# An mLSTM block with an FP4 feed-forward on one core: inputs read straight from their tensors, two batches per transfer, and the state updated by VectorE alone

## The chip, the cores and the metric

The kernel runs on one core of one Trainium2 chip. The time is device time in microseconds, from three runs. The profile is one further execution, taken by the hardware profiler; its span runs from the first to the last instruction. Engines are named as in the profile: PE is TensorE's matmuls (PEld its weight loads), DVE is VectorE, ACT is ScalarE, POOL is GpSimd, SP is SyncE. An engine's name with a q (SPq, ACTq) is its sequencer when it issues transfers.

## The reference, cut to what matters

`x` and `ctx_1024` are (8, 1024, 512) in float32, eight heads of 64.

```python
def _L0_xattn_ref(q, k, v, igate_w, igate_b, fgate_w, fgate_b, norm_w):
    gate_in = jnp.concatenate([q, k, v], axis=-1)
    ig = jnp.transpose(gate_in @ igate_w.T + igate_b, (0, 2, 1))
    fg = jnp.transpose(gate_in @ fgate_w.T + fgate_b, (0, 2, 1))
    ...
    log_f_cum = jnp.cumsum(jax.nn.log_sigmoid(fg), axis=-1)
    log_fg_mat = log_f_cum[:, :, :, None] - log_f_cum[:, :, None, :]
    log_D = jnp.where(ltr, log_fg_mat + ig[:, :, None, :], -jnp.inf)
    max_log_D = jnp.max(log_D, axis=-1, keepdims=True)
    D = jnp.exp(log_D - max_log_D)
    qk = jnp.einsum('bhsd,bhtd->bhst', qh, kh) / jnp.sqrt(jnp.float32(dh))
    C = qk * D
    normalizer = jnp.maximum(jnp.abs(jnp.sum(C, axis=-1, keepdims=True)), jnp.exp(-max_log_D))
    h = jnp.einsum('bhst,bhtd->bhsd', C / (normalizer + EPS_BACKEND), vh)
    ...                                   # layer norm per head, times norm_w

def _L0_ffn_ref(x, w_gate, w_up, w_down):
    gate = fp4_linear(x, w_gate)          # both sides quantized to FP4 in blocks of 16
    y = fp4_linear(x, w_up)
    h = jax.nn.silu(gate) * y
    return fp4_linear(h, w_down)

x = x + _L0_xattn_ref(_layernorm(x), ctx_1024, ctx_1024, ...)
x = x + _L0_ffn_ref(_layernorm(x), w_gate, w_up, w_down)
```

## The kernel before, in words

The work is cut into 64 tiles of 128 rows. Tile `t` holds 64 tokens (chunk `t // 4`) of two batches (`2p` and `2p + 1` with `p = t % 4`), so four tiles in a row cover one chunk of all eight batches, and the tiles of one `p` follow each other in time. The attention is computed chunk by chunk: within a chunk as a masked 64x64 product per head (`D`, `mask`, `dve_C`), and across chunks through a state `St[p]`, 128 partitions x 2 batches x 4 head pairs x 65 columns, which is read by `pe_u` and then updated: old state times a decay, plus the chunk's own sum from PE (`pe_st_mm`, in PSUM). The decay is the last column of `wb`, a row of gate values broadcast over partitions. The feed-forward multiplies each tile with weights held in SBUF as pairs of float16, high and low (`pe_gu`, L592; `pe_down`, L748 to L750).

Each engine runs a program of its own: a start written out by hand (`sp_start`, `act_start` and so on) in which weights are quantized and the first tiles go through the first stages, then one turn `u` after the other (`sp_turn`, `act_turn`, `pool_turn`, `dve_turn`, `pe_turn`), in which each stage works on another tile: loads for tiles `u - 1` to `u + 1`, gates for `u - 1`, attention for `u - 6`, the feed-forward's input for `u - 7`, its first half for `u - 8`, its second half for `u - 9`, the output for `u - 10`. Waits on semaphores tie the engines together; the order on each engine is fixed by these lists.

Transfers. SyncE issues nearly all, in the order of `sp_turn` (L492): `sp_xqT` (transposed copy of the quantized x for PE), `sp_cn_in` (context rows for the attention, each 64 columns of head apart, since in the second half of the columns of each head pair the two batches lie the other way round), `sp_wb_in`, `sp_c_in` (context rows for `cT`; from tile 9 on in a block order, so that VectorE's L1746 can transpose 32x32 blocks), `sp_xh_out` and `sp_xz_in` (normalized x out to `xh_dram` and back in block order), `sp_x_in` (x for the first layer norm), `sp_rows_out` (every fourth turn), `sp_stored` (the output), `sp_x1_in` (x again, for the residual), `sp_hqT` three times and `sp_mb_in`. A load whose rows come from `x` or `ctx_1024` itself takes one transfer per batch, since the two batches of a tile are far apart in DRAM. To save that, ScalarE copies the inputs inside DRAM, tile by tile in order: `act_stage_x` (L1076, two copies) and `act_stage_c` (L1068, three copies) rewrite four tiles at a time into `x_tiles` and `c_tiles`, whose outermost dimension is the tile:

```python
for k in range(3):
    e.dma_start(c_tiles[4 * g:4 * g + 4, k * S2:(k + 1) * S2, :], src[k % 2]).then_inc(S_["c_tiles"], 16)
```

They are issued in the start for groups 2 and 3, and then once every four turns (`u % 4 == 1`) for groups 4 to 15. From tile 8 (context) and tile 12 (x) on, SyncE loads from these copies, and then one transfer brings both batches.

The state update is split in two. GpSimd (`pool_St_old`, L1214, instruction L1218) multiplies all of `St[p]` by the decay once `pe_u` has read it; VectorE (`dve_St`, L1614, instruction L1620) then adds the sum from PSUM, in one instruction per batch. `sp_wb_in` for the next tile waits for `St_old`.

On VectorE, other instructions that are spoken of below: L1425 (`dve_hn`, once per tile, right after L1542, `hinv`), L1483 (`dve_xs`), L1497 (`dve_h_lo`), L1462 (`dve_h`), L1746 (`dve_cT`).

Of the kernel before, what the change touches and what calls it, by code (L numbers as in the profile page):

```python
# [75 lines left out]
def mlstm_fp4_ffn(nc, x, ctx_in, ig_w, ig_b, fg_w, fg_b, norm_w, w_gate, w_up, w_down, out):  # L76
# [20 lines left out]
    warp_dram = nc.dram_tensor("warp_dram", [NT // 4, GR * S2], F32, kind="Internal").ap()  # L97

    x_tiles = nc.dram_tensor("x_tiles", [NT, P, E], F32, kind="Internal").ap()
    c_tiles = nc.dram_tensor("c_tiles", [NT, 3 * S2, E], F32, kind="Internal").ap()  # L100

    def tokens(dram, t, b):
        return dram[2 * t.p + b, t.chunk * S2:(t.chunk + 1) * S2, :]

    with ExitStack() as stack:
# [154 lines left out]
        def state_sum(t, b):  # L260
# [16 lines left out]
            "x_in", "c_in", "cn_in", "x_tiles", "c_tiles", "mb_in", "wb_in", "max_out", "warp_out",  # L277
# [22 lines left out]

        def x_staged(t):
            return t.first >= 12

        def c_staged(t):
            return t.first >= 8

        def x_count(t):
            return 64 + 32 * min(t.first - 3, 8) + 16 * max(t.first - 11, 0)

        def x1_count(t):  # L310
            return 32 * min(t.chunk + 1, 3) + 16 * max(t.chunk - 2, 0)

        def cn_count(t):
            return 64 * min(t.first + 1, 8) + 32 * max(t.first - 7, 0)
# [1604 lines left out]
```

## Time and profile before

| | |
|---|---|
| median of 3 runs | 2227.67 us (2225.77 to 2230.52) |
| the profiled execution | 2230.32 us |
| its span | 2228.6 us |
| instructions | 46871 |
| mean granted TensorE clock | 0.902 |
| DMA | 647726 packets, 259.86 MB, mean 117 GB/s |

A page of the profile has, in this order: the busy time and share of each engine; the span in 40 slices; the DMA queues with packets, megabytes and the time of their packets as a share of sixteen DMA engines' span; the chain that ended last; the costliest groups of instructions; and the transfers by kind, with kilobytes and the median time from issue to landing. A line such as L592 is that of the kernel printed above. A timeline row has the start and the duration in us, the engine, the line, the operation and what it writes and reads, and in brackets how long the engine stood idle before it and what released it.

### The profile page before, as it was taken

Reading aid. Unit: us, or ns where it says so; the run is one execution under the profiler, and the core shown is the slowest. Engines: PE = TensorE matmul, PEld = TensorE weight load, DVE = VectorE, ACT = ScalarE, POOL = GpSimd, SP = SyncE. Lnnn points to the kernel's source line nnn. Section 1 sums busy time; section 2 is a strip of 40 time slices with the busy share of each in tenths; the row PEclk is TensorE's granted clock in tenths of the full one; section 3 lists DMA queues with packets and bytes.
Section 4 is the critical chain, followed back from the end, with each engine's and each line's share of the span. In section 5 each row is a group of like instructions: output and inputs, shape, how many; then the busy total and the mean of one; then the engine's idle time right before and its main releaser. Section 6 shows DMA issues by size and latency. Waiting matters only on the chain. (4 is left out here: it accounts for less than half of the span.)

```text
span 2228.6 us, 46871 instructions
## 1 busy us (share of the span) xinstructions
PE 1752.1 (79%) x16113; PEld 912.3 (41%) x16113; DVE 1811.8 (81%) x3327; ACT 1154.4 (52%) x2602; POOL 1220.3 (55%) x1260
## 2 busy tenths in 40 slices
PE   4444887869879696887869878686987869989998
PEld 3322443434434343443434444343443434444443
DVE  7953986959789695986969689595987959999996
ACT  7643553545555363563645456363554645655542
POOL 7843654636456463654546465463654646666663
PEclk8566988989989898998989989898999989999999
DMA  6395545546455564646545465554645545554333
GB/s 185 90 116 78 127 105 132 122 112 122 120 124 119 128 123 110 136 113 131 120 117 124 112 132 117 126 126 115 132 109 125 122 123 121 117 119 86 88 77 63
DMA packets 647726, 259.86 MB, mean 117 GB/s; under 512 B 581248, under 2 KB 603264, under 8 KB 646944
## 3 DMA queue, kind: packets, MB, share of 16 engines
q1 hardware_dynamic: 646672, 221.21, 48.6%
q10 hardware_dynamic: 816, 35.65, 3.8%
q8 instruction: 128, 2.10, 0.4%
q14 instruction: 110, 0.90, 0.1%
HBM read 159.22 MB, written 67.37 MB: 102 GB/s over the span
## 5 line engine op out<-in xcount | busy, mean ns | idle before, releaser
L592 PE MATMUL bank<-wgTh,xqT 128*128 128x512 f16 (+1 forms) x1536 | 579.7, 377 | 165.0 <-DMA xqT<-xqs 107.0
L592 PE MATMUL bank<-wuTh,xqT 128*128 128x512 f16 (+1 forms) x1536 | 578.0, 376 | 0.0
L1224 POOL TENSOR_TENSOR stage<-stage,hs 128x512 f32<-128x512 f32 (+1 forms) x192 | 213.4, 1111 | 304.4 <-DVE stage L1443 303.1
L592 PEld LDWEIGHTS bank<-wgTh,xqT 128*128 128x128 f16 x1536 | 155.0, 101 | 351.3 <-DMA xqT<-xqs 97.4
L592 PE MATMUL bank<-wgTl,xqT 128*128 128x512 f16 (+1 forms) x768 | 288.9, 376 | 0.0
L592 PE MATMUL bank<-wuTl,xqT 128*128 128x512 f16 (+1 forms) x768 | 288.2, 375 | 0.0
L748 PE MATMUL bank<-wdTh,work 128*128 128x512 f16 x704 | 269.8, 383 | 23.1 <-DMA work<-stage 22.6
L749 PE MATMUL bank<-wdTl,work 128*128 128x512 f16 x704 | 268.6, 382 | 0.0
L750 PE MATMUL bank<-wdTh,work 128*128 128x512 f16 x704 | 268.4, 381 | 0.0
L1279 POOL TENSOR_TENSOR stage<-stage,hinv 128x512 f32<-128x512 f32 (+1 forms) x192 | 210.5, 1109 | 30.7 <-DVE hinv L1542 24.1
L592 PEld LDWEIGHTS bank<-wuTh,xqT 128*128 128x128 f16 x1536 | 155.5, 101 | 154.4 <-issue 19.0
L1483 DVE TENSOR_SCALAR xs<-xam,rs 128x32 f32<-128x32 f32 x64 | 206.9, 3233 | 2.2
L934 ACT ACTIVATE junk<-xb 128x512 bf16<-128x512 f32 x60 | 37.8, 629 | 321.3 <-DMA xb<-x_tiles 313.4
L1241 POOL TENSOR_TENSOR vc<-cn,cols 128x512 f32<-128x512 f32 x64 | 66.8, 1043 | 231.4 <-DMA cn<-c_tiles 202.1
L1462 DVE SCALAR_TENSOR_TENSOR stage<-bank,wfix,stage 128x512 f32<-128x512 f32 (+1 forms) x192 | 134.1, 698 | 68.5 <-ACT stage L886 68.4
L689 PE MATMUL bank<-St,xw 64*64 64x65 f32 x2048 | 54.4, 248 | 170.5 <-DVE mb_D L1454 167.2
L886 ACT ACTIVATE stage<-bank,wfix 128x512 f32<-128x512 f32 (+1 forms) x192 | 124.5, 648 | 115.4 <-PE bank L592 113.4
L1746 DVE STREAM_TRANSPOSE cT<-cf 128x512 f32<-128x512 f32 x55 | 38.4, 698 | 171.4 <-DMA cf<-c_tiles 171.4
L1443 DVE SCALAR_TENSOR_TENSOR stage<-work,stage 128x512 f32<-128x512 bf16 (+1 forms) x192 | 164.0, 881 | 2.3
L1497 DVE TENSOR_TENSOR stage<-stage 128x512 f16<-128x512 f32 (+1 forms) x192 | 134.3, 699 | 37.6 <-ACT stage L876 37.6
L1204 POOL TENSOR_TENSOR sch<-ve,mhalf 128x8 f32<-128x8 f32 x64 | 106.2, 1659 | 98.9 <-DVE ve L1660 98.9
L1218 POOL TENSOR_TENSOR St<-St,wb 128x520 f32<-128x520 f32 x64 | 73.9, 1154 | 143.6 <-PE bank L695 143.6
(215 smaller groups left out, 3978.2 us busy)
## 6 DMA issues: line engine op xcount, KB each, us to landing
wb<-warp_dram SPq DMA_DIRECT2D x256, 64.0 KB, 2.9
mb_D<-max_dram SPq DMA_DIRECT2D x128, 128.0 KB, 3.2
out_dram<-ob SPq DMA_DIRECT2D x128, 128.0 KB, 2.4
cn<-c_tiles SPq DMA_DIRECT2D x112, 128.0 KB, 2.9
xh_dram<-xb SPq DMA_DIRECT2D x55, 256.0 KB, 2.4
xzb<-xh_dram SPq DMA_DIRECT2D x220, 64.0 KB, 2.5
cf<-c_tiles SPq DMA_DIRECT2D x220, 64.0 KB, 2.5
xb<-x_tiles SPq DMA_DIRECT2D x52, 256.0 KB, 2.7
```

The lines of the kernel that those rows point to most:

```text
L592: i = e.matmul(o[:, 0:width], x, w[:, c, n0:n0 + width], start=first and k < 2, stop=last and k >= 4)
L748: e.matmul(acc[:, :], hi, wdT[0][:, c0 + c, :], start=(c0 + c == 0), stop=False)
L749: e.matmul(acc[:, :], hi, wdT[1][:, c0 + c, :], start=False, stop=False)
L750: i = e.matmul(acc[:, :], lo, wdT[0][:, c0 + c, :], start=False, stop=(c0 + c == IC - 1))
L886: e.activation(sl[:, n0:n0 + w], pair(t, n)[0][:, 0:w], ACT.Silu, scale=wfix[:, 0:1]).then_inc(s_silu[n], 1)
L1204: e.tensor_tensor(sch[:, :], ve[:, :], mhalf[:, :], ALU.pow).then_inc(S_["sch"], 1)
L1224: e.tensor_tensor(blocks(hx[:, n0:n0 + w]), blocks(hx[:, n0:n0 + w]), per_block(hs2[:, n0 // BLOCK:(n0 + w) // BLOCK]), ALU.mult).then_inc ...
L1279: e.tensor_tensor(blocks(hx[:, n0:n0 + w]), blocks(hb[:, n0:n0 + w]), per_block(hinv[:, n0 // BLOCK:(n0 + w) // BLOCK]), ALU.mult).then_in ...
L1443: e.scalar_tensor_tensor(hx[:, n0:n0 + w], hz[:, n0:n0 + w], MAGIC, hx[:, n0:n0 + w], ALU.max, ALU.subtract).then_inc(s_h_q[n], 1)
L1462: e.scalar_tensor_tensor(hb[:, n0:n0 + w], pair(t, n)[1][:, 0:w], wfix[:, 1:2], sl[:, n0:n0 + w], ALU.mult, ALU.mult).then_inc(s_h[n], 1)
L1483: e.tensor_scalar(xs[:, :], xam[:, :], rs2[:, :], 6.0 * XS * 1e-12, ALU.mult, ALU.max).then_inc(S_["xs"], 1)
L1497: e.tensor_tensor(hqs[n][:, 1, :], hx[:, n0:n0 + w], hqs[n][:, 0, :], ALU.subtract).then_inc(s_h_lo[n], 1)
```

## The change

The copies in DRAM go, with their tensors, semaphores and counts. Every transfer that was one per batch becomes one for both: `tokens` returns a view of two batches, and `x`, the context rows, the output and the broadcast of `max_dram` each use one transfer. `sp_cn_in` has three where it had two (four for the first tiles), the block-ordered `sp_c_in` four as before, cut by batch and by half instead of by group of 32 partitions. `sp_wb_in` has two where it had four; for that the rows of one `k` are written twice to `warp_dram`, which makes `sp_rows_out` one transfer longer. On the state, `pool_St_old` goes; `dve_St` now does decay and sum in one instruction per batch and head pair, eight in all, and waits for `wb_in` and `u` itself. `sp_wb_in` for the next tile waits for `St`.

```diff
-    warp_dram = nc.dram_tensor("warp_dram", [NT // 4, GR * S2], F32, kind="Internal").ap()
-
-    x_tiles = nc.dram_tensor("x_tiles", [NT, P, E], F32, kind="Internal").ap()
-    c_tiles = nc.dram_tensor("c_tiles", [NT, 3 * S2, E], F32, kind="Internal").ap()
-
-    def tokens(dram, t, b):
-        return dram[2 * t.p + b, t.chunk * S2:(t.chunk + 1) * S2, :]
+    warp_dram = nc.dram_tensor("warp_dram", [NT // 4, 3 * QR * S2], F32, kind="Internal").ap()
+
+    def tokens(dram, t):
+        return dram[2 * t.p:2 * t.p + 2, t.chunk * S2:(t.chunk + 1) * S2, :]
...
         def sp_stored(e, t):
             e.wait_ge(S_["out"], t.done())
-            for b in range(2):
-                e.dma_start(tokens(out, t, b), ob[t.parity][b * S2:(b + 1) * S2, :]).then_inc(s_stored[t.parity], 16)
+            e.dma_start(tokens(out, t), ob[t.parity][:, :]).then_inc(s_stored[t.parity], 16)
...
-            if x_staged(t):
-                e.wait_ge(S_["x_tiles"], 32 * (t.chunk - 2))
-                e.dma_start(x1[t.slot % 4][:, :], x_tiles[t.first]).then_inc(s_x1_in[t.slot % 4], 16)
-                return
-            for b in range(2):
-                e.dma_start(x1[t.slot % 4][b * S2:(b + 1) * S2, :], tokens(x, t, b)).then_inc(s_x1_in[t.slot % 4], 16)
+            e.dma_start(x1[t.slot % 4][:, :], tokens(x, t)).then_inc(s_x1_in[t.slot % 4], 16)
...
-                e.dma_start(xb[:, :], x_tiles[t.first]).then_inc(S_["x_in"], 16)
-                return
-            for b in range(2):
-                e.dma_start(xb[b * S2:(b + 1) * S2, :], tokens(x, t, b)).then_inc(S_["x_in"], 16)
+            e.dma_start(xb[:, :], tokens(x, t)).then_inc(S_["x_in"], 16)
...
-                for b in range(2):
-                    e.dma_start(cf[b * S2:(b + 1) * S2, :], tokens(ctx_in, t, b)).then_inc(S_["c_in"], 16)
+                e.dma_start(cf[:, :], tokens(ctx_in, t)).then_inc(S_["c_in"], 16)
                 return
             e.wait_ge(S_["cT"], t.done(1))
-            e.wait_ge(S_["c_tiles"], 48 * (t.chunk - 1))
-            rows = c_tiles[t.first][0:P, :].rearrange("(q s) (k g f) -> g s k q f", s=SQ, g=P // SQ, f=SQ)
-            for g in range(P // SQ):
-                e.dma_start(cf[g * SQ:(g + 1) * SQ, :].rearrange("s (k q f) -> s k q f", k=EC, f=SQ), rows[g]).then_inc(S_["cz_in"], 16)
+            rows = tokens(ctx_in, t).rearrange("b (q s) (k g f) -> b q g s k f", s=SQ, g=P // SQ, f=SQ)
+            for b in range(2):
+                for q in range(2):
+                    e.dma_start(cf[:, :].rearrange("p (k b q f) -> p b q k f", k=EC, b=2, f=SQ)[:, b, q], rows[b, q]).then_inc(S_["cz_in"], 16)
...
-            for k in range(2):
-                at = (4 * k + t.p) * NH * S2
-                e.dma_start(mb[k * S2:(k + 1) * S2, :, :].rearrange("p h s -> p (h s)"),
-                            max_dram[t.chunk:t.chunk + 1, at:at + NH * S2].broadcast_to([S2, NH * S2])).then_inc(S_["mb_in"], 16)
+            row = max_dram[t.chunk, :].rearrange("(k n r) -> k n r", k=2, n=4)[:, t.p, :]
+            e.dma_start(mb[:, :, :].rearrange("p h s -> p (h s)"), row.unsqueeze(1).broadcast_to([2, S2, NH * S2])).then_inc(S_["mb_in"], 16)
...
-                e.dma_start(warp_dram[t.chunk, :].rearrange("(r s) -> r s", s=S2), mw[:, 1, :]).then_inc(S_["warp_out"], 16)
+                again = warp_dram[t.chunk, :].rearrange("(r s) -> r s", s=S2)
+                e.dma_start(again[0:GR, :], mw[:, 1, :]).then_inc(S_["warp_out"], 16)
+                e.dma_start(again[GR:GR + QR, :], mw[0:QR, 1, :]).then_inc(S_["warp_out"], 16)
...
-                e.wait_ge(S_["St_old"], t.done(1))
+                e.wait_ge(S_["St"], t.done(1))
                 e.wait_ge(S_["xw"], t.done(1))
-            e.wait_ge(S_["warp_out"], t.dma(4))
+            e.wait_ge(S_["warp_out"], 2 * t.dma(4))
             for par in range(2):
-                for b in range(2):
-                    at = (((par ^ b) * 4 + t.p) * 2 + par) * HC * S2
-                    e.dma_start(wb[par * DH:(par + 1) * DH, b, :, :].rearrange("p c s -> p (c s)"),
-                                warp_dram[t.chunk:t.chunk + 1, at:at + HC * S2].broadcast_to([DH, HC * S2])).then_inc(S_["wb_in"], 16)
+                row = warp_dram[t.chunk, :].rearrange("(k n r i) -> k n r i", k=3, n=4, r=2)[par:par + 2, t.p, par, :]
+                e.dma_start(wb[par * DH:(par + 1) * DH, :, :, :].rearrange("p b c s -> p (b c s)"),
+                            row.unsqueeze(0).broadcast_to([DH, 2, HC * S2])).then_inc(S_["wb_in"], 16)
...
-            if c_staged(t):
-                e.wait_ge(S_["c_tiles"], 48 * (t.chunk - 1))
-                for par in range(2):
-                    e.dma_start(cn[:, :].rearrange("s (c r d) -> s r c d", r=2, d=DH)[:, par],
-                                c_tiles[t.first][par * S2:par * S2 + P, :].rearrange("s (c r d) -> s r c d", r=2, d=DH)[:, par]).then_inc(S_["cn_in"], 16)
-                return
...
+            to = cn[:, :].rearrange("p (c r d) -> p r c d", r=2, d=DH)
+            rows = tokens(ctx_in, t).rearrange("b s (c r d) -> r b s c d", r=2, d=DH)
+            e.dma_start(to[:, 0], rows[0]).then_inc(S_["cn_in"], 16)
+            for b in range(2):
+                e.dma_start(to[HALF[1 - b], 1], rows[1, b]).then_inc(S_["cn_in"], 16)
...
-            if u % 4 == 1 and 4 * g < NT:
-                act_stage_x(e, g)
-                act_stage_c(e, g)
...
-        def pool_St_old(e, t):
-            e.wait_ge(S_["wb_in"], t.of(64, 63))
-            e.wait_ge(S_["u"], t.done())
-            last = wb[:, :, :, S2 - 1].unsqueeze(3).broadcast_to([P, 2, HC, DA])
-            e.tensor_tensor(St[t.p][:, :, :, :], St[t.p][:, :, :, :], last, ALU.mult).then_inc(S_["St_old"], 1)
...
         def dve_St(e, t):
...
-            e.wait_ge(S_["St_old"], t.done())
+            e.wait_ge(S_["wb_in"], t.of(32, 31))
+            e.wait_ge(S_["u"], t.done())
             e.wait_ge(S_["st_mm"], t.done())
             for b in range(2):
-                i = e.tensor_tensor(St[t.p][:, b, :, :], state_sum(t, b), St[t.p][:, b, :, :], ALU.add)
+                for c in range(HC):
+                    i = e.scalar_tensor_tensor(St[t.p][:, b, c, :], St[t.p][:, b, c, :], wb[:, b, c, S2 - 1:S2], state_sum(t, b)[:, c, :], ALU.mult, ALU.add)
             i.then_inc(S_["St"], 1)
```

## Rows read from the trace of the kernel before

**Rows 1.** The page, busy time: us, share of the span, number of instructions.

```profile
PE 1752.1 (79%) x16113; PEld 912.3 (41%) x16113; DVE 1811.8 (81%) x3327; ACT 1154.4 (52%) x2602; POOL 1220.3 (55%) x1260
```

**Rows 2.** Timeline of DVE, line 1425: start and duration in us.

```profile
321.49 0.64 DVE L1425 TENSOR_TENSOR un<-un,sch 128x512 f32<-128x512 f32 x1
...
1254.22 0.63 DVE L1425 TENSOR_TENSOR un<-un,sch 128x512 f32<-128x512 f32 x1
1301.16 0.64 DVE L1425 TENSOR_TENSOR un<-un,sch 128x512 f32<-128x512 f32 x1
...
1920.52 0.64 DVE L1425 TENSOR_TENSOR un<-un,sch 128x512 f32<-128x512 f32 x1
...
2032.92 0.63 DVE L1425 TENSOR_TENSOR un<-un,sch 128x512 f32<-128x512 f32 x1
...
2168.89 0.62 DVE L1425 TENSOR_TENSOR un<-un,sch 128x512 f32<-128x512 f32 x1
```

**Rows 3.** Timelines of ACT, SP and DVE, 1250 to 1300.

```profile
1254.80 1.60 ACTq L1074 DMA_DIRECT2D c_tiles<-in_ctx_dram  x2
...
1255.36 23.28 SPq L449 DMA_DIRECT2D wb<-warp_dram  x4
...
1284.77 0.71 DVE L1746 STREAM_TRANSPOSE cT<-cf 128x512 f32<-128x512 f32 x1 [13.11 <-DMA cf<-c_tiles]
```

**Rows 4.** Windows: stretch, length, PE, PEld, DVE, ACT, POOL busy, PEclk, DMA share, GB/s.

```profile
1253.00:1279.00 26.00, 20.23 (x116) 9.21 (x114) 12.38 (x24) 8.09 (x22) 8.32 (x10) 0.87 0.36 126
1920.50:2032.90 112.40, 101.90 (x998) 52.87 (x996) 109.39 (x199) 66.27 (x146) 70.12 (x70) 1.00 0.53 112
```

**Rows 5.** Timelines of DVE and POOL, 1975 to 2004.

```profile
1982.52 4.99 DVE L1483 TENSOR_SCALAR xs<-xam,rs 128x32 f32<-128x32 f32 x1
...
1986.20 1.26 POOL L1257 TENSOR_TENSOR xw<-xT,wb 128x512 f32<-128x512 f32 x1
...
1995.07 1.08 POOL L1218 TENSOR_TENSOR St<-St,wb 128x520 f32<-128x520 f32 x1 [0.39 <-PE bank L695]
```

**Rows 6.** Timeline of SP in the start: long issues after the first copies.

```profile
118.39 12.01 SPq L465 DMA_DIRECT2D cn<-in_ctx_dram  x4
...
154.81 13.62 SPq L478 DMA_TRANSPOSE wdTl<-work  x1
168.54 10.81 SPq L430 DMA_TRANSPOSE xqT<-xqs  x1
```

**Rows 7.** Lines 1462 and 1497, 400 to 2160: duration in ns, minimum/median/maximum.

```profile
L1462 DVE SCALAR_TENSOR_TENSOR stage<-bank,wfix,stage x163: 616/737/752, 409.5 to 2153.4; 128x512 f32<-128x512 f32 x109, 128x384 f32<-128x384 f32 x54
...
L1497 DVE TENSOR_TENSOR stage<-stage x165: 543/624/1418, 411.0 to 2159.3; 128x512 f16<-128x512 f32 x110, 128x384 f16<-128x384 f32 x55
```

**Rows 8.** Timeline of DVE: the state update and the instruction behind it.

```profile
2001.74 0.76 DVE L1620 TENSOR_TENSOR St<-bank,St 128x260 f32<-128x260 f32 x2
2002.42 0.69 DVE L1542 RECIPROCAL hinv<-ht 128x88 f32<-128x88 f32 x1
```

**Rows 9.** The page, DMA queues: packets, MB, share of sixteen engines' span.

```profile
q10 hardware_dynamic: 816, 35.65, 3.8%
```

**Rows 10.** DMA queues in the stretch 1253 to 1279.

```profile
q10 hardware_dynamic: 56, 2.62, 24.4%
```

**Rows 11.** The page, transfers: KB each, median us from issue to landing.

```profile
mb_D<-max_dram SPq DMA_DIRECT2D x128, 128.0 KB, 3.2
...
xb<-x_tiles SPq DMA_DIRECT2D x52, 256.0 KB, 2.7
```

**Rows 12.** DMA queues in the stretch 1984.0 to 1984.6.

```profile
q1 hardware_dynamic: 127, 0.22, 96.1%
```

**Rows 13.** DMA queues in the stretch 1982.3 to 1983.8.

```profile
q1 hardware_dynamic: 1223, 0.15, 64.7%
```

**Rows 14.** DMA queues in the stretch 1975.6 to 1976.9.

```profile
q1 hardware_dynamic: 748, 0.18, 71.1%
```

**Rows 15.** DMA queues in the stretch 0 to 199.6.

```profile
q1 hardware_dynamic: 32608, 20.59, 61.2%
```

More of the change, by code:

```diff
@@ L275, in mlstm_fp4_ffn @@
             "w_am", "w_wm", "w_row", "w_top", "w_all", "w_pw", "w_ws", "w_wi", "w_xn", "w_zb", "w_z", "w_t", "w_q", "w_qs", "w_tr", "w_hi", "w_lo",
-            "x_in", "c_in", "cn_in", "x_tiles", "c_tiles", "mb_in", "wb_in", "max_out", "warp_out",
+            "x_in", "c_in", "cn_in", "mb_in", "wb_in", "max_out", "warp_out",
             "ln1", "ln1_rs", "ln1_nb", "xh", "x_T", "c_T", "xT", "cT", "cz_in", "xh_out", "xz_in",
@@ L281, in mlstm_fp4_ffn @@
             "row34", "mc", "row_T", "cols",
-            "D", "mask", "xw", "vc", "vk", "qk", "u_old", "u", "st_mm", "St_old", "St", "sq", "un",
+            "D", "mask", "xw", "vc", "vk", "qk", "u_old", "u", "st_mm", "St", "sq", "un",
             "nrm", "vr", "ve", "sch", "hn", "x1",
@@ L299, in mlstm_fp4_ffn @@
         s_h_lo, s_hqT, s_down = ([S_[f"{k}{n}"] for n in range(NP)] for k in ("h_lo", "hqT", "down"))
[L301 to L314, printed above, removed]
         W_SRC = [lambda b: w_gate[b * P:(b + 1) * P, :], lambda b: w_up[b * P:(b + 1) * P, :],
@@ L368, in sp_x_in @@
             if t.first < 4:
-                for b in range(2):
-                    e.dma_start(xin(t)[b * S2:(b + 1) * S2, :], tokens(x, t, b)).then_inc(S_["x_in"], 16)
+                e.dma_start(xin(t), tokens(x, t)).then_inc(S_["x_in"], 16)
                 return
@@ L442, in sp_wb_in @@
             if t.has(1):
-                e.wait_ge(S_["St_old"], t.done(1))
+                e.wait_ge(S_["St"], t.done(1))
                 e.wait_ge(S_["xw"], t.done(1))
-            e.wait_ge(S_["warp_out"], t.dma(4))
+            e.wait_ge(S_["warp_out"], 2 * t.dma(4))
             for par in range(2):
-                for b in range(2):
-                    at = (((par ^ b) * 4 + t.p) * 2 + par) * HC * S2
-                    e.dma_start(wb[par * DH:(par + 1) * DH, b, :, :].rearrange("p c s -> p (c s)"),
-                                warp_dram[t.chunk:t.chunk + 1, at:at + HC * S2].broadcast_to([DH, HC * S2])).then_inc(S_["wb_in"], 16)
+                row = warp_dram[t.chunk, :].rearrange("(k n r i) -> k n r i", k=3, n=4, r=2)[par:par + 2, t.p, par, :]
+                e.dma_start(wb[par * DH:(par + 1) * DH, :, :, :].rearrange("p b c s -> p (b c s)"),
+                            row.unsqueeze(0).broadcast_to([DH, 2, HC * S2])).then_inc(S_["wb_in"], 16)
         def sp_cn_in(e, t):
@@ L455, in sp_cn_in @@
                 e.wait_ge(S_["st_mm"], t.done(1))
-            if c_staged(t):
-                e.wait_ge(S_["c_tiles"], 48 * (t.chunk - 1))
-                for par in range(2):
-                    e.dma_start(cn[:, :].rearrange("s (c r d) -> s r c d", r=2, d=DH)[:, par],
-                                c_tiles[t.first][par * S2:par * S2 + P, :].rearrange("s (c r d) -> s r c d", r=2, d=DH)[:, par]).then_inc(S_["cn_in"], 16)
-                return
-            for par in range(2):
-                for b in range(2):
-                    k = par ^ b
-                    e.dma_start(cn[k * S2:(k + 1) * S2, :].rearrange("s (c r d) -> s r c d", r=2, d=DH)[:, par],
-                                tokens(ctx_in, t, b).rearrange("s (c r d) -> s r c d", r=2, d=DH)[:, par]).then_inc(S_["cn_in"], 16)
+            to = cn[:, :].rearrange("p (c r d) -> p r c d", r=2, d=DH)
[3 more added lines that the diff above has]
+                e.dma_start(to[HALF[1 - b], 1], rows[1, b]).then_inc(S_["cn_in"], 16)
         def sp_w_in(e, m, b):
@@ L546, in _ @@
             for i in range(2):
-                e.wait_ge(s_stored[i], 32 * (NT // 2))
+                e.wait_ge(s_stored[i], 16 * (NT // 2))
         def pe_row_T(e, t):
@@ L627, in pe_c_T @@
                 e.wait_ge(S_["const"], 2)
-            e.wait_ge(S_["c_in"], t.of(32, 31))
+            e.wait_ge(S_["c_in"], t.dma(1))
             if t.has(1):
@@ L718, in pe_st_mm @@
                 e.wait_ge(S_["cT"], later.done())
-            e.wait_ge(S_["cn_in"], cn_count(t))
+            e.wait_ge(S_["cn_in"], t.of(48, 47))
             e.wait_ge(S_["vk"], t.done())
@@ L824, in act_D @@
         def act_D(e, t):
-            e.wait_ge(S_["mb_in"], t.of(32, 31))
+            e.wait_ge(S_["mb_in"], t.dma(1))
             e.wait_ge(S_["cols"], t.quads())
@@ L928, in act_ln1_sum @@
             if t.has(4):
-                e.wait_ge(S_["x_in"], x_count(t))
+                e.wait_ge(S_["x_in"], 32 + 16 * (t.first - 3))
             else:
-                e.wait_ge(s_x1_in[t.first] if t.first < 2 else S_["x_in"], 32 if t.first < 2 else 64)
+                e.wait_ge(s_x1_in[t.first] if t.first < 2 else S_["x_in"], 16 if t.first < 2 else 32)
             if t.has(1):
@@ L1016, in act_warp @@
                     e.wait_ge(S_["mc"], t.quads(4))
-                    e.wait_ge(S_["warp_out"], t.dma(4, 4))
+                    e.wait_ge(S_["warp_out"], 2 * t.dma(4, 4))
                 e.activation(mw[:, 1, :], mw[:, 0, :], ACT.Exp, bias=mc[:, half:half + 1], scale=-1.0).then_inc(S_["warp"], 1)
@@ L1066, in act_w_hi @@
                 e.copy(wsp[b % 4][:, 0, :], group(m, b)).then_inc(S_["w_hi"], 1)
-        def act_stage_c(e, g):
-            if g > 2:
-                e.wait_ge(S_["c_tiles"], 48 * (g - 2))
-            at = slice(g * S2, (g + 1) * S2)
-            src = ctx_in[:, at, :].rearrange("(p b) s e -> b p s e", b=2)
-            for k in range(3):
-                e.dma_start(c_tiles[4 * g:4 * g + 4, k * S2:(k + 1) * S2, :], src[k % 2]).then_inc(S_["c_tiles"], 16)
-        def act_stage_x(e, g):
-            if g > 3:
-                e.wait_ge(S_["x_tiles"], 32 * (g - 3))
-            src = x[:, g * S2:(g + 1) * S2, :].rearrange("(p b) s e -> b p s e", b=2)
-            for k in range(2):
-                e.dma_start(x_tiles[4 * g:4 * g + 4, k * S2:(k + 1) * S2, :], src[k]).then_inc(S_["x_tiles"], 16)
         def act_turn(e, u):
             tn = Tile(u + 1)
-            g = (u + 3) // 4
-            if u % 4 == 1 and 4 * g < NT:
-                act_stage_x(e, g)
-                act_stage_c(e, g)
             t0 = Tile(u)
@@ L1236, in pool_vc @@
                 e.wait_ge(S_["zero"], 1)
-            e.wait_ge(S_["cn_in"], cn_count(t))
+            e.wait_ge(S_["cn_in"], t.of(48, 47))
             e.wait_ge(S_["cols"], t.quads())
@@ L1369, in pool_turn @@
                 pool_vk(e, t6)
-                pool_St_old(e, t6)
             if t7.live(NT):
@@ L1418, in dve_out @@
             if t.has(2):
-                e.wait_ge(s_stored[t.parity], 2 * t.dma(2, 2))
+                e.wait_ge(s_stored[t.parity], t.dma(2, 2))
             e.scalar_tensor_tensor(ob[t.parity][:, :], down_bank(t)[:, :], osc[:, :], x1[t.slot % 4][:, :], ALU.mult, ALU.add).then_inc(S_["out"], 1)
@@ L1428, in dve_x1 @@
             e.wait_ge(S_["hn"], t.done())
-            e.wait_ge(s_x1_in[t.slot % 4], x1_count(t))
+            e.wait_ge(s_x1_in[t.slot % 4], t.dma(4))
             if t.has(1):
```

16 lines of the change are left out of this document (7 added, 9 removed).

## The prediction

> **What bounds the kernel now.** I read the page's table of busy time first: VectorE 81%, PE 79% [rows 1]. An average over unlike stretches says little, so I then followed one instruction of VectorE that comes once per tile (L1425) through the timeline and took the steps between its starts as turns. From 321.49 to 1920.52 lie 48 turns in twelve groups of four, 133.25 us a group; the four turns from 1920.52 to 2032.92 take 112.40 us, 28.1 each [rows 2]. The groups differ by one turn: that from 1254.22 to 1301.16 takes 46.9 us. The timelines of it show why. ScalarE issues five copies, the last two at 1254.80; SyncE then stands 23.28 us on four small transfers, and VectorE idles 13.11 us for the context rows [rows 3]. In the four turns without copies VectorE is busy 109.39 of 112.40 us, PE 101.90 [rows 4]. So VectorE bounds the undisturbed turn, with PE close behind, and the copies bound every fourth.
>
> Part of VectorE's busy time is waiting: one 128x32 multiplication (L1483) lasts 4.99 us and ends within 0.1 us of the end of GpSimd's xw, the last of five instructions that GpSimd runs back to back [rows 5].
>
> **Part 1, the copies go.** Twelve groups times 20.85 us (133.25 - 112.40) is 250 us. At the start two more groups of copies hold SyncE 12.01, then 13.62 and 10.81 us [rows 6]: I take 10 us for the first and 24 us for the second, 34 us, not less than 20 nor more than 50. Against the profiled execution of 2230.3 us (span 2228.6) this leaves 1946 us. The median shown is 2.7 us lower than that execution.
>
> **Part 2, the state update.** GpSimd loses 64 x 1.08 us [rows 5], and with it the wait of a VectorE instruction beside it: L1497, whose shortest is 0.54 us, lasts up to 1.42 us [rows 7], 0.87 us a turn. VectorE now does two instructions in 0.68 us (2001.74 to 2002.42) [rows 8]. A scalar_tensor_tensor with a PSUM source lasts 737 ns over 512 columns and 616 over 384 [rows 7], about 1 ns a column, so some 0.30 us over 65, of which 0.07 overlaps the next, as in the pair now: 8 x 0.23 = 1.8 us, 1.15 us more. Bounds: 0.5 more, if each costs what one of the pair does less 195 columns (0.34 - 0.195 us); 1.7 with no overlap. I take 1.15, from the nearest form. Net +0.3 us a turn, 64 turns, +18 us: 1965 us. The transfer of the next wb now waits for VectorE's update instead of GpSimd's; even the longer update ends before hn, x1 and the next turn's first transfers are through, so nothing queues behind it.
>
> By the Trainium skill, "VectorE: DVE Perf Modes", section "The TRN2 errata — SBUF-src ops pay a fixed extra latency per instruction", every short instruction pays its fixed part anew, 120 cycles with a PSUM source; the rule speaks against the split, and its figures give an estimate of +0.75 us a turn where the rows give 1.15.
>
> **Part 3, one transfer for both batches.** SyncE issues four transfers less a turn (two of wb, one of mb_D, one of the output), one more of cn, and one more of warp_dram every fourth turn; it has slack. The question is how a transfer is spread over the sixteen DMA engines. The copies on q10, 68 issues, are 35.65 MB in 3.8% of sixteen engines' span [rows 9]: 26 B/ns per engine. In the stretch in which they run, 2.62 MB take 24.4% of sixteen engines over 26 us, 3.9 engines [rows 10]. Their outermost count is four (tiles): that is why they take so long. Transfers with 64 or 128 rows outermost land in 2.7 to 3.2 us [rows 11], where 256 KB on one engine at 26 B/ns would take 10. So the spread follows the outermost count. The new transfers have, on the DRAM side, an outermost count of two (the batches) against 128 partitions in SBUF: x into xb, x into x1, the output, mb_D, and the first of cn. The four of cf have four. No row shows a transfer whose two sides differ so. Bounds: sixteen engines, at no cost; or the smaller count, two and four. I take the smaller, because the only row with a small count used just that many.
>
> By the Trainium skill, "DMA: Bandwidth & Descriptors", section "Why a DMA increments its semaphore by 16 and not by 1", a transfer runs on the largest number up to 16 that divides the slowest dimension of both sides, on the lowest-numbered engines. For the copies' four the trace agrees [rows 10]; two against 128 no run here shows yet.
>
> The price if so. Packets, from stretches of nearly one kind: 2 KB, 127 packets in 96.1% of 16 x 0.6 us, of which some 106 are large by their 0.22 MB, 85 ns [rows 12]; 128 B, 1223 in 64.7% of 16 x 1.5 us, 13 ns [rows 13]; 256 B, 748 in 71.1% of 16 x 1.3 us, 20 ns [rows 14]. Each turn each of the first two engines gets 4 x 64 packets of 2 KB (21.8 us), 256 of 256 B (5.1) and, of cf, 4 x 128 of 128 B (6.7): 33.6 us. The rest: an undisturbed turn loads each engine 0.53 of 28.1 = 14.9 us [rows 4], less what moves (2.7 + 0.6 + 1.7): 9.9 us. Sum 43.5 us against a turn of 28: these two engines would bound the kernel. SyncE waits for xh_dram to land before it asks for the next x, behind cf, which leaves them idle some 2.5 us: 46 us a turn. The start, up to 199.6 us, loads each engine 61.2%, 122 us [rows 15]; 27 transfers at 5.4, four at 5.1 and two sets of cf move there (179 us, 22 of them already counted), which makes 279; not all are needed by then, so 270. Then 53 turns of 46 (2438), eight that shrink as the loads end (two of 40, one of 38, five of 30: 268), and the tail after 2168.89, 59.7 [rows 2] and 5 for the slower store: 3041; I take 3020, since some of the start's transfers run ahead. Bounds: 35 us a turn if packets cost only their bytes at 26 B/ns (2.4 ms), 50 if packets are slowed by their neighbours (3.3 ms); I stay by the packets measured.
>
> **The rivals.** (a) *All sixteen engines serve the new transfers*, or each is cut in two again on its way to the chip, so that the change doesn't do what it says: 1965 us, the other side. Its place is the transfers of x, mb_D, the output and cn; the sign turns at about 32 us a turn, which is a load of 29 us on the busiest engine. Two engines (43.5) lose; eight (9.9 + 8.4 = 18.3) would win. For it: the stall that goes is certain and large. Against it: the quarter in [rows 10]. Chance 0.13. (b) *Two engines, and PE's clock with them*: with PE working 25 of 46 us its granted clock may fall, as to 0.87 in the stretch of the copies [rows 4]; then the chain of hqT, down and the next gates grows to 52 us a turn, 3380 us. Chance 0.16. (c) *VectorE's new updates wait for GpSimd*, as L1483 does: at most 2 us more a turn, for only sch, un and the ln1 pair run then: 2090 us with sixteen engines, still faster. Against it: L1462 has one SBUF and one PSUM source and a scalar like the new form, and never lasts over 752 ns [rows 7]. It is 0.01 of (a)'s chance.
>
> **How the numbers follow.** Two engines without the clock 0.70, (b) 0.16, (a) with (c) 0.13, a balance of the two within 0.2% 0.01. The predicted time is the first's. Its own range, 2620 to 3280, is turns of 39 to 50 us; the whole range, 2620 to 3400, takes in (b) and leaves out (a) and the bare-bytes bound. A measurement of this kernel can tell 0.2% (4.5 us). Faster 0.13, same 0.01, slower 0.86.
>
> **What would show it.** Right: no q10; x into xb and x1 landing after 7 us and more where it was 2.7; a DMA share near 0.33 with long slices near an eighth; VectorE idle for cf, ScalarE for xb, PE for hqT; turns of 46 us, all alike; 512 updates of some 0.3 us on VectorE. Wrong: turns of 28 us with landings as before, which is (a); landings of 7 us in turns under 30 would mean that the transfers have more lead than I give them.

## The result, and the profile after

The kernel after takes 2840.05 us (median of 4 runs, 2837.42 to 2843.02), the kernel before 2226.72 us beside it: a ratio of 1.275 (95% interval 1.273 to 1.278). That is slower by 613 us, within the range of 2620 to 3400 and 180 us short of the 3020 predicted.

The page of the profiled execution (2837.42 us): busy time, granted TensorE clock in 40 slices, transfers.

```profile
PE 1896.3 (67%) x16113; PEld 979.2 (35%) x16113; DVE 1904.5 (67%) x3711; ACT 1132.2 (40%) x2602; POOL 1137.7 (40%) x1196
PEclk9567797887888887887878978878888878878999
q1 hardware_dynamic: 636398, 221.30, 63.1%
```

No engine is busy over 67% of the span; before, VectorE and PE were at 81 and 79% [rows 1]. Yet the DMA engines hold packets for *more* of the time, although q10 is gone and q1 moves the same 221 MB. That contradiction leads to the cause.

Timeline of DVE, `dve_hn` (now L1361), once per tile, as in [rows 2].

```profile
230.55 0.68 DVE L1361 TENSOR_TENSOR un<-un,sch 128x512 f32<-128x512 f32 x1
...
1900.65 0.63 DVE L1361 TENSOR_TENSOR un<-un,sch 128x512 f32<-128x512 f32 x1
...
2070.76 0.63 DVE L1361 TENSOR_TENSOR un<-un,sch 128x512 f32<-128x512 f32 x1
...
2503.85 0.63 DVE L1361 TENSOR_TENSOR un<-un,sch 128x512 f32<-128x512 f32 x1
...
2770.68 0.62 DVE L1361 TENSOR_TENSOR un<-un,sch 128x512 f32<-128x512 f32 x1
```

From 230.55 to 2503.85 lie 53 turns, 42.9 us each on average. They are not alike: between 300 and 2500 us they last from 37.5 to 48.2 us and repeat every four. The last eight take 266.8 us together. The windows view over four of them (length, PE, PEld, DVE, ACT, POOL busy, PEclk, DMA share, GB/s):

```profile
1900.65:2070.76 170.11, 117.93 (x996) 59.94 (x996) 114.92 (x224) 67.28 (x156) 66.10 (x68) 0.82 0.67 79
```

The share of sixteen DMA engines is 0.67 where the prediction expected 0.33, with only 79 GB/s. The transfers view of single stretches shows why. First 1951 to 1953, where nearly only the first transfer of cn runs; then 1957 to 1961, cf; then 1976 to 1982, the output and x into x1 (packets, MB, share):

```profile
q1 hardware_dynamic: 284, 0.07, 16.0%
```

```profile
q1 hardware_dynamic: 1701, 0.22, 34.5%
```

```profile
DMA  1110111210011111111111111111111201111011
DMA packets 138, 0.28 MB, mean 47 GB/s; under 512 B 2, under 2 KB 2, under 8 KB 137
q1 hardware_dynamic: 137, 0.28, 12.7%
```

In the last stretch 12.7% of sixteen is 2.03 engines. So a transfer of 256 KB with two rows outermost is carried by two engines; its 128 packets of 2 KB take 6 x 128 / 137 = 5.6 us. By the same count cn has 2.6 packets open at a time and cf 5.5. The trace doesn't name the engine of a packet; I read these two as two and four engines on which small packets overlap by about a third.

These views count a packet where it starts. Now the same transfers view from 1971.6 to 1985.6, whole:

```profile
DMA  2110202289991111011111111111111111306999
GB/s 27 29 41 29 31 24 38 49 169 166 140 49 59 47 59 47 12 53 47 53 53 53 47 53 53 53 47 47 35 53 53 47 53 42 48 15 154 343 258 39
...
q1 hardware_dynamic: 1841, 0.92, 119.8%
```

0.92 MB fill sixteen engines by 119.8%, yet from the twelfth slice to the thirty-sixth hardly more is moved than the two engines' 53 GB/s. The time belongs to packets that start in slices 9 to 12 and stay open until data moves again in slice 37. The stretch from 1974.4 to 1975.8, slices 9 to 12 alone, has three quarters of it:

```profile
q1 hardware_dynamic: 486, 0.18, 911.3%
```

Among its packets of 256 B, which mostly last 0.018 us, 21 last 8.7 to 9.5 us, and all 21 end within 0.04 us of each other, at 1984.4. I take them for packets of the transposes into `hqT`, which are being issued then. The timeline of SP shows who stands in front of them:

```profile
1954.60 4.86 SPq L377 DMA_DIRECT2D cf<-in_ctx_dram  x4
...
1962.70 0.57 SPq L351 DMA_DIRECT2D xb<-in_x_dram  x1
...
1969.91 1.04 SPq L322 DMA_DIRECT2D out_dram<-ob  x1
1971.00 0.55 SPq L331 DMA_DIRECT2D x<-in_x_dram  x1
1971.66 12.71 SPq L340 DMA_TRANSPOSE work<-stage  x2
1984.46 0.54 SPq L386 DMA_DIRECT2D mb_D<-max_dram  x1
1985.10 2.71 SPq L340 DMA_TRANSPOSE work<-stage  x1
1987.90 3.73 SPq L397 DMA_TRANSPOSE xqT<-xqs  x1
```

And the timelines of ACT and PE, who wait for what lands (in brackets the idle time):

```profile
1971.01 0.63 ACT L896 ACTIVATE junk<-xb 128x512 bf16<-128x512 f32 x1 [7.20 <-DMA xb<-in_x_dram]
...
1992.72 2.02 ACT L795 ACTIVATE mb_D<-mb_D,cols 128x64 f32<-128x64 f32 x8 [10.43 <-DMA mb_D<-max_dram]
```

```profile
1986.98 0.61 PE L710 MATMUL bank<-wdTh,work 128*128 128x512 f16 x1 [9.08 <-DMA work<-stage]
```

Read in order: x into xb is asked for at 1962.70, and ScalarE starts on it at 1971.01, 8.3 us later. The output and x into x1 follow at 1969.91 and 1971.00, 11.2 us of work for the same two engines, and behind them come the transposes. The 256 packets of 2 KB of those two transfers end at 1984.0, and 0.4 us later the 21 long packets end. So I read the share: the other engines take up the transposes' packets and hold them until the two have come through. SyncE stands 12.71 us on issuing two transposes (2.64 before), so mb_D is asked for late and lands late. Of the waits of the whole execution (us in total, times, longest), these are the four largest that end on a transfer:

```profile
ACT junk L896 <- DMA xb<-in_x_dram: 554.4, 59, 12.0
ACT mb_D L795 <- DMA mb_D<-max_dram: 491.0, 62, 12.9
PEld bank L710 <- DMA work<-stage: 477.7, 111, 10.4
PE bank L710 <- DMA work<-stage: 456.2, 109, 14.0
```

The state update, groups and timeline of DVE:

```profile
L1558 DVE SCALAR_TENSOR_TENSOR St<-St,wb,bank 128x65 f32<-128x65 f32 x512 | 104.0, 276 | 9.2 <-PE bank L691 9.2
```

```profile
2025.57 1.62 DVE L1558 SCALAR_TENSOR_TENSOR St<-St,wb,bank 128x65 f32<-128x65 f32 x8
2027.11 0.69 DVE L1478 RECIPROCAL hinv<-ht 128x88 f32<-128x88 f32 x1
```

From the start of the updates to the start of hinv behind them it is 1.54 us for the eight, where it was 0.68 for the pair [rows 8]: +0.86 us, predicted +1.15.

### The profile page after: what moved, and what is told of

Its sections match the earlier page's. It is cut to its first block, busy times and chain, and to the rows that moved or that the text cites. A ratio compares the mean times of both kernels' runs of the same rounds, so it can differ in the third digit from the quotient of the medians.

```text
span 2835.6 us, 46678 instructions
## 1 busy us (share of the span) xinstructions
PE 1896.3 (67%) x16113; PEld 979.2 (35%) x16113; DVE 1904.5 (67%) x3711; ACT 1132.2 (40%) x2602; POOL 1137.7 (40%) x1196
## 4 chain that ended last, share of the span: by engine, by line
issue 62%; POOL 26%; PE 2%; SPq 1%; DMA 1%; DVE 1%; POOLq 1%; ACT 0%; ACTq 0%; DVEq 0%
POOL stage L1216 6%; POOL stage L1161 4%; POOL mb_D L1154 3%; POOL xw L1194 3%; POOL un L1227 3%; POOL vk L1186 2%; POOL xn L1199 2%; POOL vc L1178 2%; PE bank L554 1%; POOL rs L1205 1%; SPq L440 1%; DMA wdTl<-work 1%; DMA mb_D<-max_dram 0%; POOL nb L1209 0%; DMA work<-stage 0%
## 5 line engine op out<-in xcount | busy, mean ns | idle before, releaser
L710 PE MATMUL bank<-wdTh,work 128*128 128x512 f16 x704 | 320.5, 455 | 456.3 <-DMA work<-stage 456.2
L1374 DVE SCALAR_TENSOR_TENSOR stage<-work,stage 128x512 f32<-128x512 bf16 (+1 forms) x192 | 121.7, 653 | 720.6 <-ACT work L969 720.5
L554 PE MATMUL bank<-wgTh,xqT 128*128 128x512 f16 (+1 forms) x1536 | 568.2, 370 | 26.9 <-DMA xqT<-xqs 20.2
L1419 DVE TENSOR_SCALAR xs<-xam,rs 128x32 f32<-128x32 f32 x64 | 327.5, 5117 | 2.2
L795 ACT ACTIVATE mb_D<-mb_D,cols 128x64 f32<-128x64 f32 x512 | 129.1, 334 | 491.0 <-DMA mb_D<-max_dram 491.0
L711 PE MATMUL bank<-wdTl,work 128*128 128x512 f16 x704 | 317.8, 451 | 0.0
L712 PE MATMUL bank<-wdTh,work 128*128 128x512 f16 x704 | 314.2, 446 | 0.0
L710 PEld LDWEIGHTS bank<-wdTh,work 128*128 128x128 f16 x704 | 78.1, 111 | 589.0 <-DMA work<-stage 477.7
L651 PE MATMUL bank<-St,xw 64*64 64x65 f32 x2048 | 66.6, 287 | 253.2 <-DVE mb_D L1390 252.3
L1154 POOL TENSOR_SCALAR_AFFINE_SELECT mb_D<-mb_D 128x512 f32<-128x512 f32 (+1 forms) x128 | 84.7, 662 | 339.6 <-ACT mb_D L795 339.5
L651 PEld LDWEIGHTS bank<-St,xw 64*64 64x64 f32 x2048 | 56.9, 185 | 275.3 <-issue 274.6
```

The source lines that it names most:

```text
L554: i = e.matmul(o[:, 0:width], x, w[:, c, n0:n0 + width], start=first and k < 2, stop=last and k >= 4)
L651: i = e.matmul(U[par][HALF[b], c, :], xw[r, b, c, :], St[t.p][r, b, c, :], start=(c == 0), stop=False)
L710: e.matmul(acc[:, :], hi, wdT[0][:, c0 + c, :], start=(c0 + c == 0), stop=False)
L711: e.matmul(acc[:, :], hi, wdT[1][:, c0 + c, :], start=False, stop=False)
L712: i = e.matmul(acc[:, :], lo, wdT[0][:, c0 + c, :], start=False, stop=(c0 + c == IC - 1))
L795: i = e.activation(D[:, par, c, :], mb[:, h, :], ACT.Exp, bias=bias[:, h:h + 1], scale=-1.0)
```

## The experiments

**Whether the cut is the cause (e1).** Everything else stays as after, cf in block order too; `one(dram, t, b)` is the view of one batch, and the semaphores' counts follow.

```diff
-            e.dma_start(tokens(out, t), ob[t.parity][:, :]).then_inc(s_stored[t.parity], 16)
+            for b in range(2):
+                e.dma_start(one(out, t, b), ob[t.parity][b * S2:(b + 1) * S2, :]).then_inc(s_stored[t.parity], 16)
...
-            e.dma_start(to[:, 0], rows[0]).then_inc(S_["cn_in"], 16)
             for b in range(2):
+                e.dma_start(to[HALF[b], 0], rows[0, b]).then_inc(S_["cn_in"], 16)
```

and the same for `x1`, `xb`, `mb` and the early `cf`.

> The kernel after, with x into xb, x into x1, the output, mb_D, the first transfer of cn and the whole cf tiles of the start cut in two again, one transfer per batch; no copies in DRAM, new state update, cf in block order still four transfers of four rows outermost. Spread theory (a transfer with two rows outermost is served by two DMA engines, and all the loss comes from that): xb and mb_D land after some 3 us again, turns of about 28.4 us, all alike, 1965 us, between 1940 and 2000. Rival, rows read in place: the scattered rows of the inputs or the missing copies cost by themselves, whatever the cut: turns stay above 35 us, over 2400 us. Rival, four engines for cf are too few as well: VectorE idles for cf each turn, turns of 30 to 33 us, 2070 to 2250 us.

1971.85 us, 0.887 of the kernel before (0.884 to 0.890). That is inside the forecast of 1940 to 2000 us and far from both rivals. So 868 of the 2840 us come from the cut alone: rows read in place cost next to nothing by themselves, and four engines for cf are enough. Windows view of e1, eight turns of 28.2 us each:

```profile
1631.00:1856.90 225.90, 210.77 (x2011) 108.02 (x2009) 216.08 (x439) 126.53 (x278) 131.27 (x126) 0.98 0.51 102
```

VectorE is busy 96% of them and bounds the turn, as it did before in a turn without copies [rows 4].

**The terms one by one (e5, e7, e8).** Each is the kernel after with only the named transfers cut by batch (e7: `mb` by half, as in the kernel before).

> The kernel after, with x into x1 and the output cut in two again, one transfer per batch; x into xb, mb_D and cn stay on two rows outermost. Load theory (the turn is set by the packets that the two engines must carry): 10.4 us less on each of the two, 128 packets of 81 to 85 ns for each of the two transfers; turns of about 33 us instead of 43, 2840 - 64 x 10 = 2200 us. Transpose theory (the transposes into hqT stand behind these two transfers in the two engines, and PE waits for them): the landing of work<-stage falls from 9.5 us to about 4, PE's wait for it (456 us) goes nearly whole, 2250 to 2400 us. Both say faster; no gain (over 2750 us) would say that x into xb and mb_D hold the turn alone.

> The kernel after, with mb_D in two transfers again, 64 partitions each. Load theory: 5.3 us less on each of the two engines, turns of 38 us, 2500 us. Chain theory (ScalarE's wait for mb_D, 491 us, is only another place where the same turn is waited out): that wait goes, others grow, and less than half of the 330 us is gained: 2680 to 2840 us.

> The kernel after, with x into xb in two transfers again. Load theory: 5.3 us less on each of the two engines, turns of 38 us, 2500 us, as for mb_D. Chain theory: xb lands some 5 us earlier, ScalarE's wait for it (554 us) moves to another wait, 2680 to 2840 us.

e5 took 2406.36 us, e7 2615.07, e8 2637.20 (one run each). The gains, 434 for two transfers, 225 and 203, add up to 862 of the 868 us; for cn's remaining transfer next to nothing is left. Each transfer of 256 KB costs 3.2 to 3.5 us a turn, about 60% of the 5.6 us that it occupies on the two engines. That lies between pure load (5.3) and a pure chain (under 2.6), so e7 and e8 fell outside both their forecasts, and e5 came out 6 us above the one for the transposes. The transfers view from 1000 to 2000 us has the landing of the transposes, after and then e5:

```profile
work<-stage SPq DMA_TRANSPOSE x70, 11.5
xqT<-xqs SPq DMA_TRANSPOSE x24, 6.5
```

```profile
work<-stage SPq DMA_TRANSPOSE x85, 3.4
xqT<-xqs SPq DMA_TRANSPOSE x28, 3.3
```

With the two transfers in front of them gone from the two engines, the transposes into `hqT` land in 3.4 us, and PE's wait for them falls from 456.2 to 69.3 us. ScalarE's wait for mb_D, which is issued between them, falls with it, from 491.0 to 56.0 us, though mb_D itself wasn't changed.

**Who stands behind whom (e6).** Same load, another order:

```diff
-            if t11.live(NT):
-                sp_stored(e, t11)
-            if t6.live(NT):
-                sp_x1_in(e, t6)
...
             if t9.live(NT):
                 sp_hqT(e, t9, 2)
+            if t11.live(NT):
+                sp_stored(e, t11)
+            if t6.live(NT):
+                sp_x1_in(e, t6)
```

> The kernel after, with the output and x into x1 issued behind the last of the three transposes into hqT instead of ahead of the first: the load on each engine is the same, only who stands behind whom changes. Load theory: no change, 2800 to 2880 us. Transpose theory: the landing of work<-stage falls from 9.5 to about 5 us and the turn by 5 us or more, under 2560 us, unless the transpose into xqT, which now stands behind them, takes over the wait (2700 to 2840 us, landing of xqT over 10 us).

2916.93 us (one run), above the kernel after and outside all three forecasts. The view of 1000 to 2000 us:

```profile
work<-stage SPq DMA_TRANSPOSE x67, 3.2
xqT<-xqs SPq DMA_TRANSPOSE x23, 12.9
```

The delay has moved from one transpose to the other: it belongs to whichever transpose stands behind the two-row transfers. PE now waits 468.3 us for `xqT` (20.2 in the kernel after). Moving the slow transfers gained nothing here; why it cost 77 us more wasn't tried further (x1 is also late now: 404.0 us of wait on VectorE).

**Number and size of the transfers, or the outermost count (e11).** As e5, but the cut runs the other way:

```diff
-            for b in range(2):
-                e.dma_start(x1[t.slot % 4][b * S2:(b + 1) * S2, :], one(x, t, b)).then_inc(s_x1_in[t.slot % 4], 16)
+            for h in range(2):
+                at = slice(h * E // 2, (h + 1) * E // 2)
+                e.dma_start(x1[t.slot % 4][:, at], tokens(x, t)[:, :, at]).then_inc(s_x1_in[t.slot % 4], 16)
```

> As e5 (2406 us), with x into x1 and the output in two transfers each, but cut by columns and not by batch: again 128 KB each, the same number of transfers, with two rows outermost (packets of 1 KB, 47 ns by the median where 2 KB takes 84). Spread theory: as the kernel after, or slower by the smaller packets, 1.4 us a turn: 2820 to 2940 us, landing of work<-stage near 10 us. Rival, the number or the size of the transfers decides and not the outermost count: 2406 us, landing 3.4 us.

2874.39 us (one run). The number of transfers and their 128 KB are those of e5; cut by columns each has two rows outermost again, and the time is the kernel after's and 34 us more. The transposes into `hqT` land in 8.4 us (11.5 in the kernel after, 3.4 in e5), and PE waits 442.4 us for them. The outermost count decides. By the Trainium skill, "DMA: Bandwidth & Descriptors", section "Why a DMA increments its semaphore by 16 and not by 1", a transfer runs on the largest number up to 16 that divides the slowest dimension of both sides. The traces agree: the 2.03 engines of the stretch above are the case of two against 128, which no run had shown when the prediction was made.

**The same rule on the kernel before (e4).**

```diff
-                e.dma_start(c_tiles[4 * g:4 * g + 4, k * S2:(k + 1) * S2, :], src[k % 2]).then_inc(S_["c_tiles"], 16)
+                e.dma_start(c_tiles[4 * g:4 * g + 4, k * S2:(k + 1) * S2, :].rearrange("p s e -> s p e"), src[k % 2].rearrange("p s e -> s p e")).then_inc(S_["c_tiles"], 16)
```

and likewise for `x_tiles`.

> The kernel before, with the five copies in DRAM written and read row by row (64 outermost) instead of tile by tile (4 outermost): same bytes, same five issues. Spread theory: all sixteen engines carry them at 26 B/ns each, 2.62 MB in 6.3 us instead of 25; every fourth turn loses at most 6 us instead of 20.85, the start 20 us less: 2230 - 12 x 15 to 20.85 - 20 = 1960 to 2030 us. Rival, the copies stall the kernel by their bytes or by DRAM itself: within 40 us of 2227 us, and their packets on q10 take as long as before.

2009.62 us, 0.904 (0.901 to 0.907), as forecast. The copies themselves were not the trouble: turned to 64 rows outermost, the same bytes cost 212 us less. Queue q10 of e4 in all, then in the stretch of one group of copies, 409.8 to 420.4, and what VectorE waits for cf in all (171.4 us before):

```profile
q10 hardware_dynamic: 18496, 35.66, 5.5%
```

```profile
q10 hardware_dynamic: 1360, 2.62, 76.1%
```

```profile
DVE cT L1746 <- DMA cf<-c_tiles: 34.7, 12, 4.3
```

The 2.62 MB of a group now hold 12.2 engines for 10.6 us, where they held 3.9 for 26 us [rows 10]. Packets fell from 44 KB on average to 1.9 KB and their total time rose from 3.8 to 5.5% [rows 9], 20 B/ns per engine instead of 26. The spread is worth far more than that.

**The state update (e2, e3).** e2 is e1 with GpSimd's decay and VectorE's two additions; e3 is the kernel before with the eight operations.

> As e1_per_batch, but with the state update of before (GpSimd's decay, two additions on VectorE). By the prediction's part 2 (+0.3 us a turn for eight operations) it is 18 us faster than e1: about 1947 us; by its bounds between 53 us faster and 24 us slower than e1. Rival, VectorE waits for GpSimd in the new updates (2 us a turn): 130 us faster than e1.

> The kernel before with the new state update alone. Part 2 of the prediction: +0.3 us in each of the 52 turns that the copies don't stall, about +15 us, 2242 us; bounds 2205 to 2275. Rival, VectorE waits for GpSimd: up to 2 us a turn, 2350 us. The 512 updates show 0.27 us each, as in the kernel after.

e2 2014.03 us, 42 slower than e1; e3 2183.88 us, 0.982 (0.979 to 0.985), 38 faster than before. Both lie outside their forecasts: here the prediction's sign was wrong. Groups of DVE with their shapes apart, e2 and then e1:

```profile
L1436 DVE TENSOR_SCALAR xs<-xam,rs 128x32 f32<-128x32 f32 x64 | 271.4, 4240 | 2.2
L1396 DVE SCALAR_TENSOR_TENSOR stage<-work,stage 128x512 f32<-128x512 bf16 x128 | 105.9, 867 | 2.2
L1450 DVE TENSOR_TENSOR stage<-stage 128x384 f16<-128x384 f32 x64 | 61.1, 955 | 7.9 <-ACT stage L848 7.6
L1391 DVE SCALAR_TENSOR_TENSOR stage<-work,stage 128x384 f32<-128x384 bf16 x64 | 35.8, 560 | 61.7 <-ACT work L979 61.7
```

```profile
L1429 DVE TENSOR_SCALAR xs<-xam,rs 128x32 f32<-128x32 f32 x64 | 119.3, 1863 | 2.2
L1389 DVE SCALAR_TENSOR_TENSOR stage<-work,stage 128x512 f32<-128x512 bf16 x128 | 217.7, 1741 | 2.3
L1443 DVE TENSOR_TENSOR stage<-stage 128x384 f16<-128x384 f32 x64 | 35.8, 560 | 8.6 <-ACT stage L848 8.5
L1384 DVE SCALAR_TENSOR_TENSOR stage<-work,stage 128x384 f32<-128x384 bf16 x64 | 35.7, 558 | 42.4 <-ACT work L979 42.4
```

The update costs VectorE 55 us more in both pairs (103.9 against 48.4). But `xs` and the h products beside it, which end with GpSimd's run of instructions in some turns [rows 5], take 377.3 us together in e2 and 337.0 in e1; h_lo's last piece falls from 955 to 560 ns; VectorE's busy time falls from 1852.9 to 1825.6 us in all, its idle time before the last h_t by 19 us more. `St_old` takes GpSimd 1.15 us on average in e2. Without it GpSimd's chain is shorter by that in each turn, and I read the gain as VectorE standing behind it for less. The two pairs show the sum; which of VectorE's waits goes back to `St_old` wasn't separated.

**The price of one such transfer in a fast kernel (e10, e12).** e1 with one transfer alone put back.

> e1 (1972 us) with one transfer alone put back to two rows outermost: mb_D. Load theory, pure: the two engines then carry some 15 + 5.3 = 20 us in a turn of 28, so nothing changes: 1965 to 1985 us. Transpose theory: the third transpose into hqT and the one into xqT stand up to 5.3 us behind mb_D, PE waits for them: 1990 to 2100 us. Additive, as the steps between 2840 and 1972 were (225 us for mb_D): about 2190 us.

> e1 (1972 us) with the output alone in one transfer of two rows outermost, one issue less on SyncE. Load theory, pure: no change, 1965 to 1985 us. Transpose theory: the output is issued right ahead of x into x1 and of the transposes into hqT, which then stand up to 5.3 us less the issue of x1 behind it: 1990 to 2100 us. Additive: half of the 434 us of e5, about 2190 us.

e10 2075.48 us, 0.931 (0.929 to 0.934), e12 2086.37 us, 0.937 (0.935 to 0.939): 98 and 110 us slower than e1 by the ratios, 1.5 and 1.7 us a turn. Both lie in the forecast of 1990 to 2100 us. Load alone would cost nothing: two engines with some 20 us of packets in a turn of 28 are not full. PE's wait for `hqT`, in e1, e10 and e12:

```profile
PE bank L720 <- DMA work<-stage: 87.8, 36, 8.9
```

```profile
PE bank L718 <- DMA work<-stage: 193.0, 83, 8.9
```

```profile
PE bank L719 <- DMA work<-stage: 213.2, 51, 8.9
```

**The best of both (e9).** The kernel before with e4's order of the copies and e3's state update.

> The kernel before with both edits that helped alone: the copies in DRAM row by row (e4, 2010 us) and the new state update (e3, 38 us off). If the two add: 1972 us, level with e1 within 10 us. Rival, the update's gain lies in the stalls that e4 removed: 2000 to 2010 us.

1966.09 us, 0.8826 (0.881 to 0.884): the two gains add, and it is the fastest kernel run here, level with e1 (0.887) or some 10 us ahead of it.

## Why the prediction was right, point by point

**What bounds before, and Part 1.** The stall by copies on four engines was read rightly: e4 removed most of it without taking a byte away. 250 + 34 us less for the copies and 18 more for the update gave 1965; e1, which is that case, took 1972. But this is luck in part, for two errors cancel in it. e2, which has no copies and the old update, took 2014 us where Part 1 said 1946: the 112.40 us taken for a group without copies was too low, for the four turns from 1500.01 to 1617.56 of e2 take 29.4 us each and not 28.1. The trace of before hints at it: the second turn after a stall takes 28.6 us in nearly every group, and 27.5 in the one that was taken. And Part 2 was 60 us off in the other direction.

**Part 2.** The added work was a quarter smaller than priced (+0.86 us against +1.15). The step that failed was the gain: "with it the wait of a VectorE instruction beside it: L1497". The 0.87 us was the longest wait of one instruction; between e2 and e1 that instruction gained 0.39 us on average (955 to 560 ns). What the term left out was larger: 0.63 us a turn on `xs` and the h products, and 0.30 us of VectorE's idle time before the last h_t. These three less the 0.87 us added make 0.45 us; measured is a net -0.65 us a turn (42 us between e1 and e2) instead of +0.3, so 0.2 us of it is not assigned.

By the Trainium skill, "VectorE: DVE Perf Modes", section "The TRN2 errata — SBUF-src ops pay a fixed extra latency per instruction", the split was estimated to add 0.75 us. The trace, at 0.86, agrees roughly, and the kernel still gained.

In the kernel after itself the gain is probably hidden by the two engines' turn; no run put the old update there.

**Part 3.** Right in its core: two engines for two rows, four for four. Its terms: 2 KB packets 5.6 us for 64 on each engine (5.4 predicted); cn 512 packets at 142 per us, 3.6 us (5.1); cf's 2048 at 425 per us, 4.8 us (6.7). The last two were summed by the length of each packet, 20 and 13 ns, though small packets start before the last one has ended (142 per us at 18 ns each are 2.6 at a time). 22.4 + 3.6 + 4.8 = 30.8 us instead of 33.6; with the rest of 9.9 it makes 40.7. What is left to the turn of 42.9, 2.2 us, is a remainder and not a measured idle time of the two engines; 2.5 was predicted. Over 53 turns this is 165 us of the miss. The start, 230.55 us against 270, is 39 us more: it was costed by load alone, and I take it that part of what was counted wasn't needed by then, which no run shows. The eight last turns (266.8 against 268) and the tail (64.9 against 64.7) held. One price beside the sum was wrong: eight engines were given 9.9 + 8.4 = 18.3 us, which spreads cf over more than its four; with cf left at 6.7 it is 23.3 us, still a winner by the prediction's own bound.

What the prediction lacked was the transposes. It foresaw a DMA share of 0.33 (0.67 in the four turns), turns that are all alike (37.5 to 48.2 us), and PE idle for `hqT`, the latter by load; in fact, as I read the long packets, the transposes stand behind the two engines and hold the others with them. That the sum came out near is partly luck, for load alone says that a transfer removed brings 5.3 us a turn, and it brought 3.4; and it would have called e10 and e12 free. The point where the sign turns, "a load of 29 us on the busiest engine", stands as a bound on load only: e10 and e12, at about 20 us of load, already lost 5 to 6% of e1's time, though both still beat the kernel before. How many such transfers turn the sign wasn't run.

**Rivals.** (a), sixteen engines, fell by the stretch at 12.7% and by e11. (b) did not come: the clock fell to 0.82 in the four turns shown, but the turn stayed at 42.5 and did not grow to 52. (c) fell too: the updates took 276 ns on average in the kernel after and 275 in e3, and both pairs with the new update gained.

## What to carry to other kernels

Fewer transfers are no gain if the one that replaces two has a short outermost dimension: read the share of the DMA engines in a stretch where it runs alone, and turn the order so that a long dimension stands outermost, as e4 did, or leave it in two. Price such a transfer not by the load alone but by what is queued behind it: here the transposes behind it landed in 11.5 us instead of 3.4. And when work is taken off an engine that others stand behind, count all who wait for it, not the neighbour alone: one GpSimd instruction of 1.15 us less outweighed 0.87 us a turn more on VectorE by 0.65 us.

## What was not expected of the hardware

- Packets of 256 B that started while transposes were issued stayed open for up to 9.5 us, until 0.4 us after the two-row transfers had ended: 0.92 MB showed as 119.8% of sixteen engines, and SyncE stood 12.71 us on issuing two transposes where it had taken 2.64. In this trace a high DMA share with few GB/s was a queue and not traffic.
- Small packets overlap, if the spread by the outermost count holds for them too: 2.6 at a time for two engines at 256 B, 5.5 for four at 128 B, but 2.03 for two at 2 KB.
- Copies of 512 KB inside DRAM ran at 26 B/ns per engine in packets of 44 KB, and at 20 B/ns in packets of 2 KB.
